# The prologue of a transformer layer on one core: weight splits ahead of the second chunk's input, the sums of low parts in one row, projection copies behind them

## The edit

Only the order of instructions is changed, in the prologue. On ScalarE the split of the up weights (`high(2)`) goes ahead of the copies of the second chunk's input, that of the down weights (`high(3)`) directly behind them, the three sums follow in one row, and both projection copies come after the sums. On VectorE the reduction to the flag is done after the split of the down weights (n == 3) instead of after that of the expert gate (n == 5).

```diff
@@ scalar engine @@
             take_norm(-1, 0, 0)
             take_norm(-1, 1, 1)
             high(1)
+            high(2)
             take_norm(-1, 2, 0)
             take_norm(-1, 3, 1)
-            high(2)
+            high(3)
+            for m in range(3):
+                absolute_low(m)
             act.wait_ge(gmul_done.sem, gmul_done.at(0, 0))
             take_qkv(0, 0)
-            high(3)
-            absolute_low(0)
             take_qkv(0, 1)
-            absolute_low(1)
-            absolute_low(2)
             for n in range(4, len(staged)):
                 high(n)
             act.wait_ge(small_in, 16 * 5)
@@ vector engine @@
             norm_low(-1, 3, 1)
             for n in range(2, len(staged)):
                 low(n)
-                if n == 5:
+                if n == 3:
                     dve.wait_ge(low_ps, 1)
                     nc.vector.reduce_max(flag[:, :], ps_main[0:1, 3, 0:3], AX_X).then_inc(low_flag, 1)
```

## The computation

```python
xn = _layernorm(x, axis=-1)
s = _L0_attn_ref(xn, ...)      # 16 heads, 4 key/value heads, 8 experts, top 2
g = _silu(_L0_ffn_ref(xn, ...))
return x + s * g

# _L0_ffn_ref
g = jnp.einsum('th,ih->ti', xf, gate_w) * gate_s     # gate_w, up_w, down_w are ternary
u = jnp.einsum('th,ih->ti', xf, up_w) * up_s
hdn = jax.nn.silu(g) * u
out = jnp.einsum('ti,hi->th', hdn, down_w) * down_s
```

## Where the time went without the edit

| what | value |
|---|---|
| median of 3 runs | 1133.51 us (1132.45 to 1134.74) |
| profiled execution | 1132.98 us, span 1131.3 us |
| TensorE busy | 1037.8 us, 92% of the span |
| VectorE busy | 850.2 us, 75% |
| ScalarE busy | 583.5 us, 52% |
| GpSimd busy | 366.8 us, 32% |
| chain that ended last | TensorE 66%, VectorE 18%, issue 7%, ScalarE 5% |

### One profiled run, no edit

The page is one execution under the profiler, slowest core; times in us unless marked ns, Lnnn a source line. Parts: engine busy times, 40 slices in busy tenths (PEclk is TensorE's granted clock), DMA queues, the critical chain, the costliest instruction groups (busy, mean ns, idle before and its releaser), DMA issues.

```text
span 1131.3 us, 18730 instructions
## 1 busy us (share of the span) xinstructions
PE 1037.8 (92%) x6530; PEld 626.4 (55%) x6530; DVE 850.2 (75%) x2176; ACT 583.5 (52%) x902; POOL 366.8 (32%) x691
## 2 busy tenths in 40 slices
PE   2788999999989999899998999999999999999997
PEld 2654343278865334348885434336887543433886
DVE  5778888467878888727887888845788788883687
ACT  5744565734363665673345465564435356557342
POOL 5343312234343321222543342213344333122342
PEclk9999999999999999999999999999999999999999
DMA  8290000000158000000128300000013900000002
GB/s 216 68 122 10 2 1 2 20 20 19 62 90 83 2 2 2 2 20 19 38 76 105 37 1 3 1 21 19 1 61 80 113 2 2 1 2 20 20 20 76
DMA packets 49777, 41.32 MB, mean 37 GB/s; under 512 B 9680, under 2 KB 49168, under 8 KB 49680
## 3 DMA queue, kind: packets, MB, share of 16 engines
q1 hardware_dynamic: 49680, 40.08, 19.5%
HBM read 19.74 MB, written 4.19 MB: 21 GB/s over the span
## 4 chain that ended last, share of the span: by engine, by line
PE 66%; DVE 18%; issue 7%; ACT 5%; POOL 3%; SPq 0%; DMA 0%; DVEq 0%; ACTq 0%; POOLq 0%
PE ps_main L1318 20%; PE ps_acc L1318 9%; PE ps_acc L1593 9%; PE ps_spare L1392 9%; PE ps_main L1567 6%; PE ps_spare L1318 6%; DVE mxa L1096 5%; DVE ps_spare L1093 4%; ACT pexp L933 3%; DVE sgf L1139 2%; PE ps_spare L1414 1%; PE ps_spare L1396 1%; POOL hd_lo L752 1%; PE ps_spare L1327 1%; DVE rb L1060 1%
## 5 line engine op out<-in xcount | busy, mean ns | idle before, releaser
L933 ACT ACTIVATE pexp<-ps_main 128x1024 f32<-128x1024 f32 (+3 forms) x384 | 293.2, 809 | 173.0 <-PE ps_main L1567 170.7
L1392 PE MATMUL ps_spare<-ks,qs 96*128 96x512 bf16 (+3 forms) x768 | 228.4, 331 | 31.5 <-DVE mxa L1096 11.7
L1096 DVE TENSOR_REDUCE mxa<-ps_spare 128x1 f32<-128x512 f32 (+2 forms) x304 | 199.7, 686 | 47.8 <-PE ps_spare L1392 27.3
L765 POOL TENSOR_SCALAR_AFFINE_SELECT pexp<-pexp 128x256 f32<-128x256 f32 x256 | 102.2, 407 | 355.8 <-ACT pexp L933 353.6
L1392 PEld LDWEIGHTS ps_spare<-ks,qs 96*128 96x128 bf16 x768 | 71.7, 97 | 218.7 <-DVE mxa L1096 79.8
L1567 PE MATMUL ps_main<-qs,ks 99*128 99x512 bf16 (+3 forms) x768 | 175.4, 327 | 5.0 <-ACT pexp L933 4.6
L1093 DVE CUSTOM_DVE_ANT_0 ps_spare<-ps_spare,causal 128x384 f32<-128x384 f32 (+1 forms) x256 | 157.4, 639 | 19.8 <-PE ps_spare L1392 17.0
L1593 PE MATMUL ps_acc<-pexp,vt 128*32 128x512 f32 (+3 forms) x1536 | 163.9, 498 | 2.6 <-POOL pexp L765 2.4
L773 POOL TENSOR_TENSOR gu_lo<-sgm,gu_hi 128x512 fp32r<-128x512 f32 x64 | 82.8, 1293 | 168.8 <-ACT gu_hi L952 124.7
L952 ACT ACTIVATE gu_hi<-sgm 128x512 fp32r<-128x512 f32 x64 | 40.5, 633 | 125.4 <-DVE sgm L1294 125.4
L1567 PEld LDWEIGHTS ps_main<-qs,ks 99*128 99x128 bf16 x768 | 65.6, 98 | 69.9 <-ACT pexp L933 33.7
(11 more groups left out here) (217 smaller groups left out, 2219.8 us busy)
## 6 DMA issues: line engine op xcount, KB each, us to landing
xr<-in_L_attn_x_dram SPq DMA_DIRECT2D x100, 128.0 KB, 2.2
qs<-qkT SPq DMA_DIRECT2D x96, 128.0 KB, 7.6
out_dram<-x SPq DMA_DIRECT2D x16, 256.0 KB, 2.3
ks<-qkT SPq DMA_DIRECT2D x48, 64.0 KB, 6.0
stage_w<-in_L_attn_w_dram SPq DMA_DIRECT2D x4, 512.0 KB, 5.1
stage_w<-in_L_attn_w_dram SPq DMA_DIRECT2D x1, 1024.0 KB, 6.0
stage_w<-in_L_ffn_gate_w_dram SPq DMA_DIRECT2D x1, 704.0 KB, 6.9
stage_w<-in_L_ffn_up_w_dram SPq DMA_DIRECT2D x1, 704.0 KB, 8.5
```

The lines of the kernel that those rows point to most:

```text
L765: nc.gpsimd.affine_select(out=v, in_=v, compare_op=ALU.is_ge, fill=0.0, base=0, pattern=[[0, 2], [1, P]], channel_multiplier=-1)\
L933: nc.scalar.activation(pexp[:, n % 4, :, 0:w], ps_main[:, 2 * pr:2 * pr + 2, 0:w], ACT.Exp, scale=SCALE).then_inc(exp_done.sem, 1)
L1096: last = nc.vector.reduce_max(dst, ps_spare[:, bank_of(s), 0:nj * kn].rearrange("p (j n) -> p j n", j=nj), AX_X)
L1392: ins = nc.tensor.matmul(o, qs[0:SROWS, c, g * GH + j, (qt - c * CT) * P:(qt - c * CT + 1) * P], ks[0:SROWS, g, k0:k0 + kn], start=True, s ...
```

## Timing with the edit

New time over old: 0.9978, so close to no change.

The changed kernel takes 1130.84 us (median of 14 runs, 1129.27 to 1132.22) where the kernel before takes 1133.38 us beside it (14 runs): a ratio of 0.9978, 95% interval 0.9971 to 0.9985. That is faster by 2.5 us.

What follows compares the result with a forecast made beforehand. Bound by ScalarE copies, VectorE subtractions and weight loads, ending with wd_lo. From the load's landing at 33.4, 1.90 and 2.29 us end at 37.6 instead of 39.31: 1.7 us gained, or 2.2; forecast 1131.5 us, range 1129.7 to 1133.5.

Steps and rivals of the forecast that it cites:

- The two halves: ScalarE, prologue: up weights' copy (1.47 us) fills the 1.76 us gap; first projection's copy after the sums removes the 1.84 us wait.
- TensorE's earlier entry: TensorE, prologue: its flag comes about 5 us earlier, but little to do, as its third projection copy stands behind wd_hi.
- the load behind wd_hi: ScalarE, wd_hi: load issued at 27.39 takes 6.0 us, holding wd_hi until about 33.4; 1.7 us gained, or 2.2 if issued earlier.
- The landing of the up weights: ScalarE, first gap: the up weights land at about 16.1, so 0.6 us of that gap stays.
- The forecast way to a slower kernel: Prologue: late-landing up weights hold up the second chunk's input, TensorE meets rotated projections at half clock; 1134.3 us; slower 0.07.
- some 2.6 us earlier: ScalarE, prologue: everything from wo_hi on can start this much earlier, though not all of it reaches the end.
- The clock: TensorE, behind the 2.01 us gap: half-clock stretch (43 to 45) may move earlier, costing nothing, or lengthen; either about 1 us.

## Looking back

### Why the prediction came out on the right side, and where its terms missed

The change was forecast to bring 2.0 us (1131.5 from 1133.5); it brought 2.5 us, a ratio of 0.9978 with an interval of 0.9971 to 0.9985. Times of single instructions below are counted from the start of the span, in one traced execution of each kernel. Of each weight ScalarE copies a high part (wo_hi for the first of the later weights, wd_hi for the last expert weights) and VectorE subtracts it for the low part (wd_lo). The rotation of the projections, rb, is VectorE's first work behind wd_lo; sgf is a late product of the first feed-forward stage.

- **The main cause.** The gain is ScalarE's new order: the copy of the down weights and the three sums run in the time in which ScalarE had waited 1.84 us for the first projection, and the copy of the up weights in a gap ahead of the second chunk's input. So the splits of the later weights start 2.97 us earlier (wo_hi at 26.15 instead of 29.12), the chain of VectorE subtractions behind them moves along, and VectorE starts rb at 36.92 instead of 39.22. From rb to sgf every traced version takes 23.3 to 23.6 us, so the 2.3 us reach the end (sgf comes 2.52 us earlier, with the 0.2 us of the last point below). Most of it comes from the copy of the down weights and the sums: with these in front alone, rb came at 37.69 and the ratio was 0.9982 (0.9973 to 0.9991); with the up weights' copy in front alone, rb stayed at 39.40 and the ratio was 0.9998 (0.9989 to 1.0007).
- **The two halves don't add.** The prediction added the two gaps, the one ahead of the second chunk's input and the 1.84 us wait for the first projection, which holds only for both together. Alone, the earlier copy of the up weights only made the next wait longer: ScalarE then sat idle 3.22 us for the projection. With the sums in front as well, the same copy brings rb from 37.69 to 36.92; in the whole time the two ratios (0.9982 and 0.9978) do not stand clear of each other.
- **TensorE's earlier entry, forecast as worth little,** shows no worth: in the changed kernel with VectorE's reduction to the flag put back to its old place, TensorE entered its body 2.8 us later, rb came at 36.90 and the ratio was 0.9976 (0.9966 to 0.9986). ScalarE's copy of the third projection still stands behind wd_hi, and in the changed kernel TensorE sits idle 3.37 us for it.
- **The step that was mis-sized: the load behind wd_hi.** The prediction let the 1 MB load of the last expert weights hold wd_hi until 33.4 and rb gain 1.7 us, 2.2 at best. The mechanism was right: ScalarE sat idle 1.44 us for this load ahead of wd_hi, and VectorE 0.56 us for wd_hi ahead of wd_lo. But the load was issued 0.36 us earlier (27.03 instead of 27.39), took 5.7 us instead of 6.0, and wd_hi began at 32.77; rb gained 2.30 us. With the load issued ahead of the five small loads of scales that stand before it (at 23.32) both idle gaps were gone; the ratio was then 0.9971 (0.996 to 0.9982), not clear of 0.9978. In the changed kernel the queue that issues the loads was held by these five, 6.4 KB in all, from 22.34 to 26.99, single ones for 0.47 to 1.72 us; the load of 1 MB behind them held it 0.59 us. The Trainium skill, DMA: Bandwidth & Descriptors, section Rules for kernel authors, says that a load whose last dimension is not contiguous becomes one descriptor for each element, and the loads of scales are of that form. No row here counts the descriptors of one load; the trace shows only how long each held the queue, and that did not go with the number of elements: of the two loads for scale_g, the one of 2.5 KB held it 0.47 us and the one of 0.2 KB 1.04 us. Why the small ones hold it so long stays open.
- **The landing of the up weights.** It was put at 16.1, with 0.6 us of the gap lost. In the trace of the changed kernel the copy could start at 14.62, and in that with the copy in front alone at 15.92; both times it ended by the time TensorE delivered the second chunk's input. The forecast way to a slower kernel, by a late landing, did not occur.
- **A sum that does not follow from its terms.** The prediction let the splits start some 2.6 us earlier. With 0.6 us of the first gap of 1.76 lost and the second of 1.84 gone, its own terms give 3.0; 2.97 was measured. The slip cost the forecast nothing, since the load and not ScalarE's order set the start of wd_hi.
- **The clock, forecast as worth about 1 us either way,** was worth 0.2 us in the traces. In the profiled execution before, TensorE ran at 0.50 of its clock from 43 to 45; the stretch from rb to sgf took 23.55 us there, 23.33 in the changed kernel, where the half clock lay ahead of the turned projections, and 23.35 in the kernel before with eight further products keeping TensorE busy ahead of them and the clock at 1.00, whose ratio was 0.9998 (0.9989 to 1.0007). The prediction gave no sum for its 1 us. TensorE's own rows would bear it out: four of its products took 1.71 us at the half clock (from 42.61) and the next four of the same size 0.93 us at the full one (from 47.39). But in the two kernels with the full clock there, the chain that ended last goes through that stretch mostly over VectorE and ScalarE, so little of what TensorE loses reaches the end.

### What to carry to other kernels

Where an engine does its work in the order of the program, as ScalarE here, filling one gap pays only if the next wait on that engine isn't set by another engine; work out the whole row of waits up to the instruction that hands over to the chain, and move work into the last of them first. Then look at what the freed engine meets next: here a load queued behind small ones took back 0.6 us. Price a slower engine by how far the chain moves between two landmarks, not by its own rows. One kernel shows this; that it holds for others is not shown.

### What the runs showed of the hardware

- A gap of 2 us on TensorE did not always bring the half clock behind it. Behind 2.01 us of idle the profile of the kernel before shows a granted clock of 0.85, 0.50 and 0.80 in the three windows of 2 us from 41 to 47; in the kernel with the up weights' copy moved alone, the gap was 1.98 us and the clock 1.00 in all three windows.
- The column of the granted clock can be wrong ahead of the first drop that it shows. In the changed kernel, where that drop comes after 35 us, this window reads 1.00 (the third number from the end):

```profile
26.30:31.70 5.40, 5.40 (x14) 4.38 (x14) 3.74 (x6) 5.02 (x7) 1.68 (x4) 1.00 0.86 200
```

while in its timeline 512-column products start 0.43 us apart, against 0.23 us later on:

```profile
27.30 0.63 PE L1317 MATMUL ps_main<-xnT_hi,fgate_hi 128*128 128x512 f32 x1
27.72 0.63 PE L1317 MATMUL ps_main<-xnT_lo,fgate_hi 128*128 128x512 f32 x1
...
40.39 0.39 PE L1317 MATMUL ps_main<-xnT_hi,fup_hi 128*128 128x512 f32 x1
40.62 0.39 PE L1317 MATMUL ps_main<-xnT_lo,fup_hi 128*128 128x512 f32 x1
```

0.43 us for 512 columns is the level of 1.2 GHz, 0.23 us nearly that of 2.4 GHz. So TensorE was at the lower level here from its entry into the body at 26.29, and not only from 36 to 39. The Trainium skill, TensorE: Matmul & The Clock Gate, section Seeing it yourself, warns not to trust the single records of the clock fully and to check them against another measure; this trace agrees.
